# Expert blocks in seven table steps, beside attention from slot 20, with expert weights loaded one per slot

### What does this kernel compute?

```python
x = x + xattn(layernorm(x), ctx, Wq, Wk, Wv, Wout, bout)      # softmax over 64 rows, 8 heads
r = layernorm(x)
probs = softmax(r @ W_router)                                 # 8 experts
p, idx = top_k(probs, 2); p = p / (sum(p) + 1e-8)
weights = sum_k p_k * one_hot(idx_k)
hidden = silu(r @ W_gate[e] + b_gate[e]) * (r @ W_up[e] + b_up[e])
x = x + sum_e weights[e] * (hidden @ W_out[e] + b_out[e])
```

### What does the change do?

The table is made in seven steps, for tiles 1 to 7, each on DVE in the last slot of the tile that follows two later. Steps 1 to 6 place 8 full blocks each, step 7 the other 24. Pairs begin at slot 20 instead of 30. A pair's rows are loaded three slots ahead, and the first pair of a step waits for its step's tile to be scattered. SP loads expert e in slot e with four transfers in place of one load of all experts, x two tiles ahead of it is loaded up front and the others in slots 1, 5, 9, 13, the other weights in slots 8 to 12. POOL centres one expert's weights per slot in slots 2 to 9.

```diff
-    EARLY_TILES = 5
-    EARLY = (2 * TOK * EARLY_TILES - E * (P - 1)) // P // 2 * 2
-    F0 = G - 2
+    STEPS = {t: (8 * (t - 1), 8 * t) for t in range(1, NT - 1)}
+    STEPS[NT - 1] = (8 * (NT - 2), BLOCKS)
+    F0 = 5 * KT
...
-            for t in range(2, NT):
+            for t in (2, 3):
                 sp.dma_start(x_all[:, t, :, :], x_t[t]).then_inc(x_sem[t], 16)
-            sp.dma_start(wgu[:, :, 0:M], Wg.rearrange("e p m -> p e m")).then_inc(S["wgu_loaded"], 16)
-            sp.dma_start(wgu[:, :, M:2 * M], Wu.rearrange("e p m -> p e m")).then_inc(S["wgu_loaded"], 16)
-            sp.dma_start(wgu_last[:, :, 0:M], Wg[:, D - 1, :].partition_broadcast(P)).then_inc(S["wgu_last_loaded"], 16)
-            sp.dma_start(wgu_last[:, :, M:2 * M], Wu[:, D - 1, :].partition_broadcast(P)).then_inc(S["wgu_last_loaded"], 16)
-            sp.dma_start(wo[:, :, :, :].rearrange("p e m d -> p (e m) d"), Wo.rearrange("e (m p) d -> p (e m) d", p=P)
-                         ).then_inc(S["wo_loaded"], 16)
-            sp.wait_ge(S["pad_rows_ready"], 1)
-            sp.dma_start(lists[E * LIST:E * LIST + P, :], pad_rows[:, :]).then_inc(S["pads_saved"], 16)
-            sp.dma_start(bo_all[:, :, :], bo.partition_broadcast(P)).then_inc(S["bo_loaded"], 16)
+
+            def load_expert(e):
+                sp.dma_start(wgu[:, e, 0:M], Wg[e]).then_inc(wgu_sem[e], 16)
+                sp.dma_start(wgu[:, e, M:2 * M], Wu[e]).then_inc(wgu_sem[e], 16)
+                sp.dma_start(wgu_last[:, e, 0:M], Wg[e, D - 1:D, :].partition_broadcast(P)).then_inc(wgu_sem[e], 16)
+                sp.dma_start(wgu_last[:, e, M:2 * M], Wu[e, D - 1:D, :].partition_broadcast(P)).then_inc(wgu_sem[e], 16)
...
             def load_rows(j):
+                for t, (n0, n1) in STEPS.items():
+                    if 2 * j == n0:
+                        sp.wait_ge(S["table_ready"], 2 * t)
+                        if t == NT - 1:
+                            sp.wait_ge(S["pads_saved"], (E + 1) * 16)
+                        sp.wait_ge(S[f"lists_saved{(t - 1) % 2}"], ((t - 1) // 2 + 1) * 2 * KT * 16)
                         sp.wait_ge(S[f"lists_saved{t % 2}"], (t // 2 + 1) * 2 * KT * 16)
...
+                if s < E:
+                    load_expert(s)
+                if k == 1 and t + 4 < NT:
+                    sp.dma_start(x_all[:, t + 4, :, :], x_t[t + 4]).then_inc(x_sem[t + 4], 16)
...
             def centre(e):
+                pool.wait_ge(wgu_sem[e], 64)
...
-                if s == (EARLY_TILES + 1) * KT + 2:
-                    table(0)
-                if s == (NT + 1) * KT + 2:
-                    table(1)
+                if k == 3 and t - 2 in STEPS:
+                    table(t - 2)
```

More of the change, by code:

```diff
@@ L46, in xattn_moe_kernel @@
     BLOCKS = 2 * PAIRS
-    EARLY_TILES = 5
-    EARLY = (2 * TOK * EARLY_TILES - E * (P - 1)) // P // 2 * 2
-    F0 = G - 2
+    STEPS = {t: (8 * (t - 1), 8 * t) for t in range(1, NT - 1)}
+    STEPS[NT - 1] = (8 * (NT - 2), BLOCKS)
+    F0 = 5 * KT
     SLOTS = F0 + PAIRS + 4
     PAIR = 2 * BT * J
-    assert D == P and H * J == TOK and MC == 2 and BT == 2 and E == 8 and NT % 2 == 0
+    assert D == P and H * J == TOK and 2 * TOK == 8 * P and MC == 2 and BT == 2 and E == 8 and NT % 2 == 0
     x_t = x.rearrange("(t b) (s p) d -> t p (b s) d", b=BT, p=P)
@@ L139, in xattn_moe_kernel @@
         slot = sb("slot", [P, 2, KT, 2], I32)
-        cnt = sb("cnt", [1, 2, E])
+        cnt = sb("cnt", [1, E])
         n_raw = sb("n_raw", [1, E])
@@ L149, in xattn_moe_kernel @@
         c_take = sb("c_take", [1, E])
+        c_new = sb("c_new", [1, E])
         d_done = sb("d_done", [1, E])
@@ L179, in xattn_moe_kernel @@
         names = (
-            "wq_loaded wk_loaded wv_loaded wout_loaded ctx_loaded bout_loaded wr_loaded wr_last_loaded wgu_loaded wgu_last_loaded "
+            "wq_loaded wk_loaded wv_loaded wout_loaded ctx_loaded bout_loaded wr_loaded wr_last_loaded "
             "bias_loaded wo_loaded bo_loaded consts_ready ident_ready cmat_ready tri_ready base_ready sel_zero bout_split bout_moved0 bout_moved1 "
@@ L193, in xattn_moe_kernel @@
         xr_sem = [sem(f"xr_loaded{n}") for n in range(NXR)]
+        wgu_sem = [sem(f"wgu_loaded{e}") for e in range(E)]
         x_sem = [sem(f"x_loaded{t}") for t in range(NT)]
@@ L290, in _ @@
                 t, k = divmod(s, KT)
-                if s == 4 * KT:
+                if s < E:
+                    load_expert(s)
+                if k == 1 and t + 4 < NT:
+                    sp.dma_start(x_all[:, t + 4, :, :], x_t[t + 4]).then_inc(x_sem[t + 4], 16)
+                if s == E:
+                    sp.dma_start(wo[:, :, :, :].rearrange("p e m d -> p (e m) d"), Wo.rearrange("e (m p) d -> p (e m) d", p=P)
+                                 ).then_inc(S["wo_loaded"], 16)
+                if s == E + 1:
+                    sp.dma_start(bo_all[:, :, :], bo.partition_broadcast(P)).then_inc(S["bo_loaded"], 16)
+                if s == E + 4:
+                    sp.wait_ge(S["pad_rows_ready"], 1)
+                    sp.dma_start(lists[E * LIST:E * LIST + P, :], pad_rows[:, :]).then_inc(S["pads_saved"], 16)
                     sp.wait_ge(S["wgu_centred"], E)
@@ L298, in _ @@
                     move_b(t + 1)
-                if 0 <= s - F0 + AHEAD < PAIRS:
-                    load_rows(s - F0 + AHEAD)
                 if 0 <= s - (NT + 1) * KT - 2 < KT:
@@ L303, in _ @@
                     fill_pads(2 * (s - (NT + 1) * KT - 2) + 1)
+                if 0 <= s - F0 + AHEAD < PAIRS:
+                    load_rows(s - F0 + AHEAD)
             for n in range(3):
@@ L457, in load_experts @@
             def load_experts(j):
[L458 to L461, removed]
+                for t, (n0, n1) in STEPS.items():
+                    if 2 * j == n0:
+                        pe.wait_ge(S["table_ready"], 2 * t)
                 for n in (2 * j, 2 * j + 1):
@@ L717, in centre @@
             def centre(e):
-                if e == 0:
-                    pool.wait_ge(S["wgu_loaded"], 32)
-                    pool.wait_ge(S["wgu_last_loaded"], 32)
+                pool.wait_ge(wgu_sem[e], 64)
                 gp.tensor_tensor(wgu[:, e, :], wgu[:, e, :], wgu_last[:, e, :], ALU.subtract).then_inc(S["wgu_centred"], 1)
@@ L747, in _ @@
                     ln1_pow(t + 2)
-                if KT <= s < KT + 4:
-                    centre(2 * (s - KT))
-                    centre(2 * (s - KT) + 1)
+                if 2 <= s < E + 2:
+                    centre(s - 2)
                 if 0 <= s - 2 * KT - 2 < NT * KT:
@@ L879, in slots @@
                                     ).then_inc(S["pads_ready"], 1)
-                if t in (EARLY_TILES - 1, NT - 1):
-                    V.tensor_copy(cnt[:, t // (NT - 1), :], R_ps[0:1, 64 + KT * E:64 + (KT + 1) * E]).then_inc(S["cnt_ready"], 1)
+                if t in STEPS:
+                    wait(dve, "table_ready", 2 * (t - 1))
+                    V.tensor_copy(cnt[:, :], R_ps[0:1, 64 + KT * E:64 + (KT + 1) * E]).then_inc(S["cnt_ready"], 1)
                 V.tensor_tensor(oh_pos[:, :, :, :], oh[:, :, :, :], o.unsqueeze(2).to_broadcast([P, KT, 2, E]), ALU.mult
@@ L888, in slots, with table @@
                     V.tensor_reduce(slot[:, t % 2, :, :], oh_pos[:, :, :, :], AX_X, ALU.add).then_inc(S["slot_ready"], 1)
-            def table(late):
-                n0, n1 = (EARLY, BLOCKS) if late else (0, EARLY)
+            def table(t):
+                n0, n1 = STEPS[t]
                 n = n1 - n0
-                at = [13 if late else 0]
+                last = t == NT - 1
+                at = [(t - 1) * 11]
                 def step(ins):
@@ L900, in table @@
                 p3 = past[:, 0:n, :]
-                dve.wait_ge(S["cnt_ready"], late + 1)
-                if not late:
+                dve.wait_ge(S["cnt_ready"], t)
+                if t == 1:
                     V.memset(done[:, :], 0.0)
-                step(V.tensor_scalar(n_raw[:, :], cnt[:, late, :], 1.0 / P, (1.0 if late else -1.0) * 127.0 / 256.0, ALU.mult, ALU.add))
+                step(V.tensor_scalar(n_raw[:, :], cnt[:, :], 1.0 / P, (1.0 if last else -1.0) * 127.0 / 256.0, ALU.mult, ALU.add))
                 step(V.tensor_scalar(n_blk[:, :], n_raw[:, :], ROUND, ROUND, ALU.add, ALU.subtract))
@@ L916, in table @@
                 V.tensor_scalar(exp_at[:, n0:n1], t_exp[:, 0:n], float(E - 1), None, ALU.min).then_inc(S["table_ready"], 1)
+                V.tensor_tensor(c_left[:, :], avail[:, :], c_blk[:, :], ALU.subtract)
                 step(V.tensor_reduce(t_sum[:, 0:n], t_prod[:, 0:n, :], AX_X, ALU.add))
+                V.tensor_scalar(c_take[:, :], c_left[:, :], float(n), 0.0, ALU.add, ALU.max)
                 step(V.scalar_tensor_tensor(t_row[:, 0:n], iota_b[:, 0:n], float(P), t_sum[:, 0:n], ALU.mult, ALU.add))
+                V.tensor_tensor(c_new[:, :], c_take[:, :], avail[:, :], ALU.min)
```

(1 more changed line is left out.)

### Where does the old version spend its time?

The page is one execution under the profiler, slowest core; times in us unless marked ns, Lnnn a source line. Parts: engine busy times, 40 slices in busy tenths (PEclk is TensorE's granted clock), DMA queues, the critical chain, the costliest instruction groups (busy, mean ns, idle before and its releaser), DMA issues.

```text
span 377.4 us, 6239 instructions
## 1 busy us (share of the span) xinstructions
PE 279.7 (74%) x1440; PEld 191.5 (51%) x1440; DVE 205.4 (54%) x718; ACT 148.9 (39%) x307; POOL 202.3 (54%) x239
## 2 busy tenths in 40 slices
PE   5879409797979696886708999599899999997000
PEld 5645206565646463654407676365566666664000
DVE  1465602787868778599813544632333333333196
ACT  2445302545454644335205657134344544542000
POOL 4222270737676877485655177777765555556200
PEclk9999956999999999899857999789999999999555
DMA  7049970302213130402224024332342222110496
GB/s 196 0 118 308 283 190 0 76 10 73 56 56 87 56 84 23 104 25 69 64 50 111 23 78 109 105 108 63 103 107 77 77 67 73 49 41 28 152 324 191
DMA packets 48807, 35.98 MB, mean 95 GB/s; under 512 B 6177, under 2 KB 45751, under 8 KB 48772
## 3 DMA queue, kind: packets, MB, share of 16 engines
q1 hardware_dynamic: 40196, 25.05, 25.4%
q0 software_dynamic: 4352, 8.43, 7.0%
q10 hardware_dynamic: 4224, 2.10, 1.9%
HBM read 18.15 MB, written 11.64 MB: 79 GB/s over the span
## 4 chain that ended last, share of the span: by engine, by line
PE 41%; DVE 16%; POOL 11%; issue 10%; SPq 8%; DMA 8%; ACT 5%; DVEq 1%; POOLq 0%; ACTq 0%
PE G_ps L479 11%; PE O_ps L394 6%; PE Y_ps L498 5%; POOL expert_rows_scratch L714 5%; PE T_ps L489 4%; POOL token_rows_scratch L733 4%; PE S_ps L371 3%; DMA expert_rows_scratch<-xn_b,slot 3%; SPq L258 2%; PE T_ps L358 2%; DVE x_all L982 2%; DVE x_all L977 2%; PE T_ps L361 2%; ACT xn_a L586 2%; ACT pT L568 2%
## 5 line engine op out<-in xcount | busy, mean ns | idle before, releaser
L733 POOL DMA_INDIRECT token_rows_scratch<-y_sb,xr x72 | 70.6, 981 | 40.2 <-DVE y_sb L941 22.8
L479 PE MATMUL G_ps<-wgu,xrT 128*128 x144 | 70.2, 611 | 0.0
L705 POOL TENSOR_TENSOR probs<-probs,r_inv 128x512 f32<-128x512 f32 x32 | 33.4, 1044 | 50.1 <-DVE r_inv L824 49.7
L394 PE MATMUL O_ps<-b_sb,pT 128*128 128x128 f32 x256 | 40.3, 305 | 20.2 <-ACT pT L568 19.4
L931 DVE TENSOR_TENSOR h_sb<-G_ps,g_act 128x256 f32<-128x256 f32 x72 | 29.8, 422 | 36.6 <-ACT g_act L608 36.4
L394 PEld LDWEIGHTS O_ps<-b_sb,pT 128*128 128x128 f32 x256 | 34.2, 207 | 29.0 <-ACT pT L568 26.2
L498 PEld LDWEIGHTS Y_ps<-wo,hT 128*128 128x128 f32 x288 | 38.0, 195 | 21.1 <-issue 20.6
L812 DVE TENSOR_REDUCE s_max<-S_ps 128x8 f32<-128x512 f32 x32 | 22.0, 688 | 44.5 <-PE S_ps L371 44.4
L941 DVE TENSOR_TENSOR y_sb<-Y_ps,bo_all 128x128 f32<-128x128 f32 x72 | 17.7, 286 | 45.3 <-issue 29.6
L498 PE MATMUL Y_ps<-wo,hT 128*128 x288 | 38.9, 279 | 3.4 <-DVE y_sb L941 3.4
L613 ACT COPY hT<-T_ps 128x512 f32<-128x512 f32 x36 | 21.0, 584 | 49.3 <-PE T_ps L489 49.3
(11 more groups left out here) (138 smaller groups left out, 410.2 us busy)
## 6 DMA issues: line engine op xcount, KB each, us to landing
xr<-expert_rows_scratch SPq DMA_DIRECT2D x72, 64.5 KB, 1.8
b_sb<-bs SPq DMA_DIRECT2D x32, 128.0 KB, 2.9
y_in<-token_rows_scratch SPq DMA_DIRECT2D x8, 512.0 KB, 5.0
x_all<-in_x_dram SPq DMA_DIRECT2D x8, 256.0 KB, 4.6
xn_b<-xn_a SPq DMA_DIRECT2D x8, 256.0 KB, 2.8
out_dram<-x_all ACTq DMA_DIRECT2D x8, 256.0 KB, 4.4
token_rows_scratch<-y_sb,xr POOLq DMA_INDIRECT x72
wgu<-in_L_ffn_W_gate_dram SPq DMA_DIRECT2D x1, 1024.0 KB, 8.5
```

Of the source, the lines that this page charges most:

```text
L394: last = mm(O_ps[:, k * D:(k + 1) * D], pT[:, g % 2, q, :], b_sb[:, t % 2, k // 2, q, :], start=False, stop=(k == KT - 1 and q == HP - 1))
L479: mm(G_ps[i][:, :], xrT[:, j % 2, i * P:(i + 1) * P], wgu[:, bass.ds(expert[2 * j + i], 1), :].rearrange("p a m -> p (a m)"), start=True, ...
L705: gp.tensor_tensor(probs[:, g % 4, :, :], probs[:, g % 4, :, :], r_inv[:, g % 2, :].unsqueeze(2).to_broadcast([P, H, J]), ALU.mult).then_i ...
L733: gp.indirect_dma_start(results, bass.IndirectOffsetOnAxis(ap=xr[:, j % NXR, i, D:ROW].bitcast(U32), axis=0), y_sb[:, j % 3, i, :], None, ...
```

### How long did it take before?

| what | value |
|---|---|
| time, median of 3 (lowest, highest) | 381.8 us (380.25, 383.83) |
| profiled execution: own time, span | 379.43 us, 377.4 us |
| busy PE, DVE, POOL, ACT | 279.7, 205.4, 202.3, 148.9 us |
| PE busy in 0 to 40, 40 to 65 | 30.19 of 40, 10.31 of 25 us |
| PE, DVE, POOL busy in 100 to 140 (attention alone) | 32.40, 31.72, 28.68 of 40 us |
| PE, POOL busy in 225 to 260 (pairs and both kinds of scatter) | 30.68, 26.91 of 35 us |
| PE busy in 300 to 345 (pairs alone) | 44.46 of 45 us |
| scatter of result rows (L733), of token rows (L714) | 981 ns x72, 1035 and 958 ns x32 each |

### Did it help?

The edit saved 7.7% of the run time.

The changed kernel takes 353.05 us at the median (350.88 to 360.67), the kernel before 381.5 us beside it: a ratio of 0.9226, 95% interval 0.9153 to 0.9299, 7.7% faster. The profiled execution took 354.83 us with a span of 353.0 us, 24.4 us less than before. Medians are taken over all executions of a kernel and ratios over those in the faster of two states alone, so a ratio is not always the quotient of the medians beside it.

A forecast was written before the change was run, and what follows sets the result against it. The chain of slots, attention then pairs with PE busiest, then an unchanged tail, was taken to set the end; -12 at the start, -8 in the middle, +7 for tables gave -13, about 369 us, range 357 to 379.

The forecast's parts named there:

- the start: PE's 14.5 us wait for the context rows of tile 1 mostly goes with one expert loaded per slot: -12 us.
- the middle: Slots 20 to 32 take 100 us, 27 more than now; ten pairs fewer behind them give -35 us: net -8 us.
- the tables: More tables on DVE, about 4 us each with 8 blocks; those at slots 15 and 19 delay attention, later ones partly: +7 us.
- behind attention: Ten pairs fewer remain after the twelve slots: -35 us; in slots 32 to 41 four scatters per slot keep POOL the limit.
- The mixed slots: Slots 20 to 32, twelve pairs beside attention: PE work 4.2 + 3.4 us, allowed 8.3 us a slot, 100 us.
- attention's gaps: Attention leaves PE idle about a fifth of the time, so part of the pairs, at most 35 us added, fits there.
- The vanished wait: In the twelve slots, the 8.8 us wait for the first pair's rows vanishes with three slots between row load and use.

### Why the forecast had the direction right and the size too small

The forecast was 369 us, from -12 at the start, -8 in the middle and +7 for tables. The kernel took 353 us, below the range of 357 to 379. The step that failed is the price of the middle: twelve slots that hold attention and pairs were priced at 8.3 us each, 100 us together, and took 89.3 us, and the tables, put at +7 us, cost 0.6 us in slots 8 to 20. An error the other way, 6.4 us too much taken off behind attention, hid part of it.

The gain has two causes that act independently: the new loads alone give a ratio of 0.949, everything else alone, with the loads put back, 0.969, and their product 0.920 lies within the interval of the 0.9226 of both. The new order of loads is the larger: alone it took 366.85 us against 381.54, since PE's wait of 14.5 us for a transfer that SP had issued behind all loads fell to 0.4 us. Starting the pairs at slot 20 instead of 30, all else equal, took another factor of 0.967, from 365.95 to 353.05 us. That second gain does not show as less idle time: in the two profiled executions PE was idle for 65.4 us from slot 9 on with early pairs and for 63.9 without, but did the same matmuls in 222.6 busy us instead of 233.2. In slots 9 to 31 its granted clock was 1.00 with early pairs and 0.91 without. Matmuls at the lower clock also stretch over gaps that pairs could have filled, so these runs do not separate the higher clock from the filled gaps.

- **The start: right as a wait, too small as a price.** The forecast said that PE's wait of 14.5 us for the context rows of tile 1 would go, because SP issued their transfer behind all loads. The wait is 0.7 us after the change. Slots 1 to 9 fell from 50.9 to 34.1 us: some 14 us in slots 1 to 5, and 3 more in slots 5 to 9, where before the granted clock after that wait was 0.86 and now is 1.00. That is 16.7 us, and 17.0 with the new loads alone; the forecast -12 looks met (-12.5 us by the router of tile 0) only by luck, since in the profiled execution slot 1 began 4.1 us later than before. The change alone does not bring that about: with nothing but the issue of the pad stores moved from SP to ACT, slot 1 began at 26.25 us (26.82 before), and the span was 349.0 us. The medians differ by 28.5 us, more than the spans' 24.4, because the profiled execution before was 2.1 us below its median and the one after 1.8 us above.
- **The mixed slots: price too high.** Slots 20 to 32 were given 100 us, 8.3 us a slot, from PE work of 4.2 us for attention and 3.4 us for a pair. They took 89.3 us. The 4.2 us came from slots in the middle of attention, where PE also makes score and value matrices for the tiles ahead. The last three tiles have few of these left. PE's matmuls in slots 8 to 20 before (line, engine, operation, count, busy us, mean ns, idle time before), then in slots 20 to 32 after:

```profile
L358 PE MATMUL T_ps<-ctxT,m_w 96*128 96x256 f32 x24 | 6.2, 380 | 0.0
L361 PE MATMUL T_ps<-n_w,ctxT 96*128 96x512 f32 x12 | 6.2, 594 | 0.0
```

```profile
L487 PE MATMUL G_ps<-wgu,xrT 128*128 x44 | 21.5, 612 | 0.0
...
L506 PE MATMUL Y_ps<-wo,hT 128*128 x80 | 10.6, 275 | 0.0
...
L370 PE MATMUL T_ps<-n_w,ctxT 96*128 96x512 f32 x8 | 4.1, 593 | 0.0
...
L367 PE MATMUL T_ps<-ctxT,m_w 96*128 96x256 f32 x8 | 2.1, 379 | 0.0
```

  The score and value matrices are 12.4 us before (L358, L361) and 6.2 after (L367, L370). Nor do the twelve slots hold all stages of twelve pairs, since a pair's stages lie in slots that follow one another: gate and up ran for 11 pairs (L487, 4 matmuls a pair) and down for 10 (L506, 8 a pair). PE was busy for 79.1 of the 89.3 us, 6.6 us a slot instead of 7.6.
- **What ten pairs cost beside attention.** Against the same kernel with pairs from slot 30, the early pairs add 2.0 us to slots 9 to 21, 19.5 us to slots 21 to 31 and 4.9 us to slots 31 to 45, 26.4 us together, and take away 35.3 us of pairs alone. The forecast expected part of the pairs to fit into attention's gaps. From slot 9 to 31 PE's idle time fell only from 23.7 to 20.9 us, and from 31 to 45 it rose by 5.0; its busy time up to slot 45 rose by 24.3 us, though the ten pairs alone had kept it busy for 34.9. The missing 10.6 us go with the clock, a term that the forecast didn't have: with pairs from slot 30, slots 29 to 31 ran at a granted clock of 0.52 and PE was busy for 10.31 us; with pairs from slot 20 PE did those slots and some one and a half pairs more (67 matmuls instead of 40, 18 to a pair) in 10.64 busy us, at 1.00. These are sums over one profiled execution of each kernel; no run held the clock alone fixed.
- **The vanished wait: right as a wait, not clear in the time.** The forecast counted on the wait of about 9 us for the first pair's rows going. It went (slots 29 to 31 fell from 18.83 to 10.56 us with pairs still at slot 30), yet that kernel took 365.95 us and the loads alone 366.85. Its profiled execution lost 7.2 us up to slot 9. From slot 9 on it took 297.1 us against 302.2: PE idled 7.8 us less, and was busy for 2.7 us more. The whole times don't resolve these 5 us.
- **The tables: over-priced.** +7 us was nearly the full length of two tables of 4 us, as if DVE had no idle time. A table of 8 blocks lasts 3.1 us. With everything else alike, slots 9 to 17, which hold the first one, took 41.80 us against 39.83 without, and slots 9 to 29 with three more tables took 1.4 us more. Slots 8 to 20 of the changed kernel took 61.4 us, 0.6 more than before. The last table, of 24 blocks, does cost: PE waits 3.6 us behind it, but it waited 3.9 us behind the last table of the kernel before.
- **Behind attention: -35 was too much.** Ten pairs of 3.53 us did leave (35.3 us), but slots 31 to 45 grew from 66.3 to 72.6 us. The forecast had said that POOL would limit them as before; it limits them more, since its result scatters now begin ten slots earlier, beside the token scatters. Before, POOL once stood idle for 9.5 us in that stretch; after, it did 60 instructions instead of 49, and from 223 to 277 us it never paused for more than 0.3 us. The rows of the next pairs then come late. PE's waits in that stretch after the change:

```profile
PE T_ps L497 <- DVE h_sb L938: 7.3, 4, 3.6
PE T_ps L477 <- DMA xr<-expert_rows_scratch: 5.0, 3, 2.5
```

  With one of four scatters a slot left out, the wait for rows falls from 5.0 to 0.7 us, the last token scatter starts at 254.7 instead of 266.4 us, and the stretch takes 65.8 us, its old length. With SP's pad stores moved to ACT it took 71.3 us.

By the routers of tiles 0, 3 and 6 the sum is -12.5 before slot 8, +0.6 for slots 8 to 20, +16.1 for slots 20 to 32 and -28.6 behind: -24.4 us. Forecast were -12, +7, +27 and -35, -13 in all.

### What carries over to other kernels?

A load queue issued in order can be part of the critical path where a small transfer between stages stands behind bulk loads, as here with 14.5 us: look for the transfer that compute waits for and ask what was issued ahead of it. When work of a second stage is moved beside a first, price the mixed slots with the first stage's work in those very slots, not its average, and count serial work on an engine with idle time by that idle time. Compare busy time as well as idle time before and after: here the idle time hardly changed, and the same matmuls took 10.6 us less at a higher granted clock. Then ask which engine the moved work loads besides the one it fills: here POOL's scatters gave back 6 us.

### What did the hardware show that was not expected?

With pairs from slot 30, PE's granted clock falls inside attention; PE's longest stop ahead of the fall shown here was 2.1 us, in steps of 4 us from that kernel:

```profile
144.00:148.00 4.00, 3.45 (x21) 2.25 (x18) 3.52 (x25) 1.68 (x3) 2.93 (x4) 1.00 0.31 74
148.00:152.00 4.00, 2.28 (x10) 1.26 (x10) 3.79 (x23) 1.02 (x3) 1.02 (x3) 1.00 0.53 132
152.00:156.00 4.00, 2.55 (x8) 1.76 (x9) 3.83 (x13) 1.21 (x2) 3.17 (x4) 0.53 0.06 19
156.00:160.00 4.00, 4.00 (x17) 2.46 (x16) 2.32 (x9) 0.00 (x0) 3.18 (x4) 0.62 0.05 17
160.00:164.00 4.00, 3.76 (x22) 2.51 (x22) 1.68 (x6) 2.40 (x5) 3.07 (x4) 1.00 0.10 33
```

Behind a step in which PE was busy for 2.28 of 4 us, the clock was 0.53 and 0.62 of full speed in the next two (its lower level is 1.2 of 2.4 GHz); behind a step with PE busy for all 4 us it was 1.00 again. In the changed kernel it stayed at 1.00 from slot 1 to slot 31. The Trainium skill, page "TensorE: Matmul & The Clock Gate", section "What's actually happening", says that the throttled clock is the default and that activity releases it; the trace agrees on the second, with 0.52 in slots 29 to 31 without early pairs and 1.00 with them. That the throttled clock is the default no run here shows.

Pairs beside attention make ACT (ScalarE) switch between functions, and at these switches it loads its function table anew:

```profile
L616 ACT ACT_TABLE_LOAD x10 | 12.8, 1283 | 0.2
L583 ACT ACT_TABLE_LOAD x7 | 9.0, 1283 | 0.1
```

These are slots 20 to 32 after the change, 1283 ns each. Over the span ACT has 18 more instructions than before and 21.6 us more busy time. ACT was busy for 50.6 of 62.9 us in slots 21 to 29, PE for 57.4, so PE stayed the busier. The Trainium skill, page "ScalarE: Activation LUTs", section "What ACT_TABLE_LOAD costs", gives the same 1283 ns for the load itself; the trace agrees.

The first score matrices on PE took 3.79 us in one execution and 5.72 us in another with the same instructions (16 matmuls of line L358 before, L367 after). The rows read a granted clock of 1.00 in both. The whole change with only the issue of the pad stores moved to ACT showed 3.79 us again, so the change alone does not set it; whether the execution or the program does stays open, as each kernel was profiled once.
